# Queries of three batches projected in the expert phase instead of at the start of attention, with the opening items of that phase reordered

**Profiler page.** How to read it: one execution, slowest core, us unless ns; L and a number is a source line. 1 busy time by engine, 2 the same in 40 slices (tenths; PEclk the granted TensorE clock), 3 DMA queues, 4 the chain that set the end, 5 groups by cost and what they waited for, 6 DMA issues and landing times. The chain is left out here.

```text
span 2755.0 us, 39694 instructions
## 1 busy us (share of the span) xinstructions
PE 2203.2 (80%) x13714; PEld 1654.7 (60%) x13714; DVE 1752.8 (64%) x3807; ACT 1188.0 (43%) x1683; POOL 581.6 (21%) x547
## 2 busy tenths in 40 slices
PE   5898729994999679999999968999718919629992
PEld 4433519993533368888888853332508908419992
DVE  4697348875799347778787745774526746626663
ACT  3476316651277435454545433665214403224440
POOL 4111243425211120000000011000342263151114
PEclk8799769997999789999999986999758959859996
DMA  4432017633522034545454533220016231053213
GB/s 144 147 100 73 16 67 248 229 130 107 143 76 60 8 117 143 176 130 169 135 176 145 171 99 79 59 57 19 6 59 217 92 77 52 14 191 101 100 53 101
DMA packets 187712, 295.21 MB, mean 107 GB/s; under 512 B 25040, under 2 KB 105449, under 8 KB 187552
## 3 DMA queue, kind: packets, MB, share of 16 engines
q1 hardware_dynamic: 179872, 274.65, 32.3%
q0 software_dynamic: 7680, 18.52, 2.4%
HBM read 238.28 MB, written 55.31 MB: 107 GB/s over the span
## 5 line engine op out<-in xcount | busy, mean ns | idle before, releaser
L846 ACT ACTIVATE att_probs<-att_ST 128x1024 f32<-128x1024 f32 x384 | 378.2, 1023 | 203.8 <-PE att_ST L707 100.8
L807 DVE TENSOR_REDUCE att_M<-att_SA 128x1 f32<-128x512 f32 x512 | 318.7, 683 | 75.2 <-PE att_SA L692 73.2
L692 PE MATMUL att_SA<-att_Ks,att_Qs 48*128 48x512 f32 x768 | 285.1, 520 | 37.5 <-DMA att_Qs<-qparts 22.5
L692 PEld LDWEIGHTS att_SA<-att_Ks,att_Qs 48*128 48x128 f32 x768 | 116.1, 196 | 208.6 <-DVE att_M L807 110.8
L81 PE MATMUL experts_Y<-matrices_W_high,experts_hT_high 128*128 128x256 f32 x768 | 227.5, 296 | 1.8 <-DVE experts_hT_low L76 1.7
L707 PE MATMUL att_ST<-att_Qs,att_Ks 50*128 50x512 f32 x768 | 187.8, 466 | 46.9 <-DMA att_Qs<-att_mT 22.9
L83 PE MATMUL experts_Y<-matrices_W_high,experts_hT_low 128*128 128x256 f32 x768 | 215.1, 280 | 0.0
L82 PE MATMUL experts_Y<-matrices_W_low,experts_hT_high 128*128 128x256 f32 x768 | 214.9, 280 | 0.0
L744 PE MATMUL att_O<-att_probs,att_Vg 128*32 128x512 f32 x1536 | 211.6, 624 | 1.6 <-ACT att_probs L846 1.6
L76 POOL TENSOR_TENSOR matrices_W_low<-matrices_raw,matrices_W_high 128x2048 fp32r<-128x2048 f32 x29 | 133.8, 4614 | 367.2 <-ACT matrices_W_high L1808 367.2
L803 DVE CUSTOM_DVE_ANT_0 middle_spread<-att_SA,middle_pen 128x512 bf16<-128x512 f32 x256 | 161.5, 687 | 77.0 <-PE att_SA L692 63.4
(11 more groups left out here) (415 smaller groups left out, 5762.2 us busy)
## 6 DMA issues: line engine op xcount, KB each, us to landing
gated_raw<-in_w_gated SPq DMA_DIRECT2D x136, 384.0 KB, 4.2
matrices_raw<-in_L_ffn_w SPq DMA_DIRECT2D x32, 1024.0 KB, 6.4
gated_comb<-comb SPq DMA_DIRECT2D x128, 256.0 KB, 3.6
matrices_raw<-in_L_ffn_W SPq DMA_DIRECT2D x16, 1024.0 KB, 7.1
qparts<-att_probs SPq DMA_DIRECT2D x48, 256.0 KB
att_Ks<-kparts SPq DMA_DIRECT2D x96, 128.0 KB, 2.8
att_Qs<-qparts SPq DMA_DIRECT2D x96, 128.0 KB, 3.3
kparts<-att_probs SPq DMA_DIRECT2D x32, 256.0 KB
```

Of the source, the lines that this page charges most:

```text
L692: nc.tensor.matmul(SA[:, slot, :], Qs[rows, g, j2, qt * P:(qt + 1) * P], Ks[rows, g, j2, :], start=True, stop=True).then_inc(sa_ready, 1)
L807: ins = nc.vector.tensor_reduce(M[:, G % 2, c:c + 1], SA[:, at % RING, :], AX.X, ALU.max)
L846: nc.scalar.activation(probs[:, kt % 2, j2], ST[:, j2], ACT.Exp).then_inc(exp_done, 1)
```

**Old kernel.**

| what | value |
|---|---|
| time, median of 3 (2751.02 to 2757.36) | 2751.5 us |
| time of the profiled execution | 2756.78 us |
| its span | 2755.0 us |
| mean granted TensorE clock | 0.879 |
| TensorE busy | 2203.2 us (80%) |
| VectorE busy | 1752.8 us (64%) |
| ScalarE busy | 1188.0 us (43%) |
| GpSimd busy | 581.6 us (21%) |
| one row-maximum operation on VectorE (L803, 128x512), mean of 256 | 687 ns |
| low part of the next matrices on GpSimd (L76, 128x2048), mean of 29 | 4614 ns |
| granted clock in the slice from 1653 to 1722 us | 0.6 |
| granted clock in the slices from 1033 to 1584 us | 0.9 |
| loads of keys for attention, issue to landing, median | 2.8 us |
| loads of queries for attention, issue to landing, median | 3.3 us |

**Computes.**

```
# layer 1, experts: for each expert e (2 shared, 32 routed, 8 picked for a token)
h = silu(xn @ w_gate[e].T) * (xn @ w_up[e].T) * weight[token, e]
x = x + h @ w_down[e].T
# layer 2, attention: queries from the new x, keys and values from the context
q = layernorm(x) @ Wq.T + bq ;  k = ctx @ Wk.T + bk ;  v = ctx @ Wv.T + bv
x = x + softmax(mask(q k.T / 4)) v @ Wo.T + bo
```

**Change tried.**

- Queries of batches 0, 1 and 2 become side items of the expert phase, at units 29 and 33 of the batch after. The last batch's two queries are still projected in attention, behind the 6th and 12th leading score. Logits, routing, routing weights and the turned x of the batch before move one unit earlier, mask tiles of unit 30 move to 28 and of 31 to 33 move one earlier.
- Ahead of the first unit, value and key items alternate, beginning before the logits; the weights are loaded and split one by one, values' weights first; VectorE interleaves the routing of batch 0 with the keys' low parts.
- A key's high part comes straight from PSUM on ScalarE, and its low part from PSUM in one VectorE operation, (bank + bias) - high. GpSimd has no part in it.
- The query weights are scaled when they are split. The buffer `full` goes; the hidden product stays in `sil`.
- In attention, the ones of `Ks` are set group by group, and each group's keys and queries are loaded as soon as its ones are set.

```diff
+    TURN, LOGITS, ROUTE, COMB, CUT, LAST, QUERY = (4, 5), 7, 8, 19, 23, (26, 27), (29, 33)
+    ROWS, MASK = (12, 15, 18, 21), (28, 30, 31, 32)
+        if c and e in QUERY:
+            items.append(("query", c - 1, QUERY.index(e)))
-    first_items = [("turn", 0, 0), ("turn", 0, 1), ("logits", 0, 0)] + KI + [("comb", 0, 0)] + VI
+    mixed = [i for pair in zip(VI, KI) for i in pair]
+    first_items = mixed[:2] + [("turn", 0, 0), ("turn", 0, 1)] + mixed[2:3] + [("logits", 0, 0)] + mixed[3:10] + [("comb", 0, 0)] + mixed[10:]
...
+                def project_queries(item):
+                    _, b, m = item
+                    for h in range(2):
+                        freed(pe, ("last", b, h))
+                    s = slot(item)
+                    for kd in range(KD):
+                        mm = product(nc, SD[:, s, :], Wq[:, kd, m * P:(m + 1) * P], k.xnT[:, kd, b * S:(b + 1) * S],
+                                     kd == 0, kd == KD - 1)
+                    mm.then_inc(side_ready, 1)
...
-                    nc.scalar.activation(full[:, i % 2, :], SD[:, s, :], ACT.Identity, bias=bk[:, m:m + 1]).then_inc(side_free[s], 1)
-                    freed(act, item)
-                    nc.scalar.copy(hid.high[:, i % NHID, :], full[:, i % 2, :]).then_inc(k_high, 1)
+                    nc.scalar.activation(hid.high[:, i % NHID, :], SD[:, s, :], ACT.Identity, bias=bk[:, m:m + 1]).then_inc(k_high, 1)
...
+                def keys_low(item):
+                    _, b, m = item
+                    i, s = KI.index(item), at[item] % 2
+                    dve.wait_ge(k_high, i + 1)
+                    v.scalar_tensor_tensor(out=hid.low[:, i % NHID, :], in0=SD[:, s, :], scalar=bk[:, m:m + 1],
+                                           in1=hid.high[:, i % NHID, :].bitcast(F32), op0=ALU.add, op1=ALU.subtract
+                                           ).then_inc(side_free[s], 1)
...
+                    if what in ("key", "value") and item in first_items[first_items.index(("logits", 0, 0)):]:
+                        for _ in range(2 if stage < STAGES else 0):
+                            route(0, stage)
+                            stage += 1
...
                 if keyed:
...
+                    for g in range(NG):
+                        sp.wait_ge(ones_set, g + 1)
+                        load_stacks(sp, 0, g)
+                        if g == 0:
+                            sp.dma_start(w.bv[:], w.bv_src).then_inc(bv_loaded, 16)
+                    for s in range(KD):
+                        store(s)
                     place_maxima(0)
```

More of the change, by code:

```diff
@@ L448, in heads_attend_phase @@
         LEAD = 2 * UA + GH
[L449 to L451 removed]
+        ITEMS = 6
+        FIRST = 0 if keyed else 2 * ITEMS
+        ALL = KD if keyed else B * ITEMS
+        EVERY = LEAD // 6 if keyed else LEAD // (ALL - FIRST)
         SLOTS = 4
         QK = ("k", "q")
[L454 removed]
+        scale = {"k": 1.0, "q": 1.0 if rope or keyed else DH ** -0.5}
         bias, tabs = w.bias, w.tabs
@@ L519, in item_behind @@
             q, after = divmod(n, EVERY)
-            return FIRST + q if after == EVERY - 1 and FIRST + q < B * ITEMS else None
+            return FIRST + q if after == EVERY - 1 and FIRST + q < ALL else None
         def load_stack(eng, stack, source, order, sem, b, g):
@@ L528, in load_stack, with load_stacks @@
                                   ).then_inc(sem[g], 16)
[L530 to L533, removed]
+        def load_stacks(eng, b, g):
+            for i in range(0 if keyed else 2):
+                eng.wait_ge(stored[i], 16 * 2 * (b + 1))
             load_stack(eng, Ks, k.kparts, ((0, 0, 2), (2, 0, 1)), k_loaded, b, g)
-        def load_queries(eng, b, g):
             for i in range(2):
[L538 to L541, removed]
+                if keyed and b == B - 1:
+                    eng.wait_ge(stored[i], 16 * 2)
+                elif not keyed:
                     eng.wait_ge(stored[2 + i], 16 * 2 * (b + 1))
             load_stack(eng, Qs, k.qparts, ((0, 0, 1), (1, 0, 2)), q_loaded, b, g)
-        def load_stacks(eng, b, g):
-            load_keys(eng, b, g)
-            load_queries(eng, b, g)
         with nc.Block() as block:
@@ L645, in last_items @@
                 def last_items(p):
-                    for i in range(p - BANKS, p):
+                    for i in range(max(p - BANKS, 0), p):
                         taken(i)
@@ L873, in take @@
                     nc.scalar.copy(parts.high[:, i % SLOTS], full[:, i % 2, :]).then_inc(high_ready, 1)
-                if not rope:
+                if not rope and not keyed:
                     act.wait_ge(bias_scaled, 1)
-                for p in range(B * ITEMS):
+                for p in range(ALL):
                     take(p)
-                for i in range(SLOTS):
-                    act.wait_ge(stored[i], 16 * 2 * (B * ITEMS // SLOTS if keyed else B))
+                for i in range(KD if keyed else SLOTS):
+                    act.wait_ge(stored[i], 16 * 2 * (1 if keyed else B))
                 for T in range(NGB * TPB):
@@ L914, in low @@
                     low_part(nc.gpsimd, parts[:, s % SLOTS], full[:, s % 2, :]).then_inc(low_ready, 1)
-                if not rope:
+                if not rope and not keyed:
                     nc.gpsimd.tensor_scalar(q_bias[:], bias["bq"][:], scale["q"], None, ALU.mult).then_inc(bias_scaled, 1)
-                nc.gpsimd.memset(Ks[:].bitcast(F32), 1.0).then_inc(ones_set, 1)
+                for g in range(NG):
+                    nc.gpsimd.memset(Ks[:, g].bitcast(F32), 1.0).then_inc(ones_set, 1)
                 if layer == 0:
                     nc.gpsimd.memset(zero[:], 0.0).then_inc(zero_set, 1)
-                for s in range(ITEMS if keyed else SLOTS):
+                for s in range(0 if keyed else SLOTS):
                     low(s)
@@ L928, in _ @@
                     pool.wait_ge(bv_loaded, 16)
[L929 to L932, removed]
                 else:
@@ L936, in _ @@
                     pool.wait_ge(v_taken, 2)
[L937 to L940, removed]
+                for g in range(NG):
+                    copy_values(g)
+                for s in range(KD) if keyed else range(2 * SLOTS, 3 * SLOTS):
+                    low(s)
                 for G in range(NGB):
                     split_maxima(G)
[L943 to L947, removed]
                     if G == 0 and not keyed:
@@ L2020, in gated_phase @@
         side_free = [ph.sem(f"side_free{i}") for i in range(2)]
-        gate_loaded, kv_loaded, small_loaded = (ph.sem(n) for n in ("gate_loaded", "kv_loaded", "small_loaded"))
+        gate_loaded, small_loaded = ph.sem("gate_loaded"), ph.sem("small_loaded")
+        kv_loaded = [ph.sem(f"kv_loaded{i}") for i in range(3)]
+        q_high, q_stored, bias_scaled = ph.sem("q_high"), ph.sem("q_stored"), ph.sem("bias_scaled")
         kv_high, kv_split = ph.sem("kv_high"), ph.sem("kv_split")
-        k_high, k_low = ph.sem("k_high"), ph.sem("k_low")
+        k_high = ph.sem("k_high")
+        queries = Pair.of(ph, "queries", [P, S])
         k_stored = [ph.sem(f"k_stored{i}") for i in range(NHID)]
@@ L2069, in store_keys, with store_queries @@
                     sp.dma_start(k.kparts[heads, 0:DH, tokens], hid.high[:, i % NHID].bitcast(F32)).then_inc(k_stored[i % NHID], 16)
-                    sp.wait_ge(k_low, i + 1)
+                    freed(sp, KI[i])
                     sp.dma_start(k.kparts[heads, DH:2 * DH, tokens], hid.low[:, i % NHID].bitcast(F32)
                                  ).then_inc(k_stored[i % NHID], 16)
+                def store_queries(b, m):
+                    heads, tokens = slice(m * 8, (m + 1) * 8), slice(b * S, (b + 1) * S)
+                    sp.wait_ge(q_high, KD * b + m + 1)
+                    sp.dma_start(k.qparts[heads, 0:DH, tokens], queries.high[:].bitcast(F32)).then_inc(q_stored, 16)
+                    freed(sp, ("query", b, m))
+                    sp.dma_start(k.qparts[heads, DH:2 * DH, tokens], queries.low[:].bitcast(F32)).then_inc(q_stored, 16)
                 def load_matrices(u):
@@ L2119, in _ @@
                         store_weights(c + 1)
+                    if c > 1 and e in (0, 4):
+                        store_queries(c - 2, e // 4)
                     load_matrices(u)
                     load_weights(u)
+                for m in range(KD):
+                    store_queries(B - 2, m)
+                sp.wait_ge(q_stored, 32 * KD * (B - 1))
                 for i in range(NHID):
@@ L2193, in side @@
                     {"turn": turn, "last": turn, "logits": logits, "comb": turn_weights, "key": keys, "value": values,
-                     "mask": turn_mask}[item[0]](item)
+                     "query": project_queries, "mask": turn_mask}[item[0]](item)
                 def up(u):
@@ L2250, in hidden_high @@
                             act.wait_ge(k_stored[i], 32 * len(range(i, len(KI), NHID)))
```

(82 more changed lines are left out.)

77 lines of the change are left out of this document (29 added, 48 removed).

**Estimate beforehand.** The prediction took TensorE to bound the expert loop and attention's start to lie wholly on the path. It summed 2751.5 - 29 (attention) + 8.5 (loop) - 2 (ahead of the first unit) = 2729 us, range 2718 to 2741.

**Effect.** Change in run time: -0.45%.

The changed kernel takes 2742.79 us (median of 5 runs, 2740.82 to 2744.18) against 2757.36 us of the kernel before (5 runs, 2751.02 to 2757.81): ratio 0.9955, 95% interval 0.9941 to 0.9970, that is 0.45% faster. The forecast was 2729 us, with 2718 to 2741 as its range, so the result lies just beyond the slow end of the range. The forecast gain was 22.5 us, from the median then known, and the measured one is 14.6 us.

A forecast was written before the change was run, and what follows sets the result against it.

The forecast's parts named there:

- The start of attention: First projection to first exponentials, 67.3 us before: queries already in HBM save 29 us, all on the path.
- The expert loop: TensorE binds the loop; six query items at 1.42 us each add 8.5 us.
- ScalarE and VectorE have room beside them: Expert loop: both engines were said to have room beside the six added query items on TensorE.
- Ahead of the first unit: Before the first expert unit: earlier start, routing perhaps 2 us shorter, held banks stopping TensorE; gain taken as 2 us.
- the matrices' low parts come last: Ahead of the first unit: the matrices' low parts come at the end; no size of its own.
- The base: Whole kernel before the change: 2751.5 us, from which the forecast sum starts.
- The rival named for a slower end: Attention saving shrinks to 8 us at low clock, routing costs 10 us ahead of units: 2762 us; chance of slower 0.03.

**Why the prediction was wrong.**

**The start of attention: right, a little small.** The forecast was 29 us less, by queries already in HBM, fewer projections among the leading scores, and no stores to wait for ahead of the exponentials. It measured 31.9 us: 14.8 up to the first row maximum, 7.2 in the 36 leading maxima, 9.9 from there to the first exponentials. The main cause of the faster kernel is this: the projections of three batches' queries, and the stores and loads that the scores and the exponentials waited for, no longer stand at the start of attention. With the queries of three batches projected in attention again and only the first batch's moved, the start took 57.7 us instead of 41.2: the first part stayed, the other two came back. In the first part the first load of queries is issued 5.5 instead of 20.4 us after the last turned activations. That comes from the queries that lie ready in HBM, from the ones set group by group and from the new order of the loads together; the keys' first load, which waits for ones alone, came 2.8 us sooner. No run parts these.

**The expert loop: the step that failed.** The forecast had six query items at 1.42 us, 8.5 us in all, "ScalarE and VectorE have room beside them", and put the new places of the logits, the mask tiles and the queries at nothing. The items' own price was right (1.37 us, the unit with the second query of a batch measured 5.55 us against 4.18). But the loop grew by 15.9 us. Room on VectorE is not the point: an item needs the PSUM bank of the item two before, and where that holds turned activations, VectorE frees it at the end of the following unit. The change put a mask tile and the first query two units behind the turned activations whose banks they need, where three units had been kept before (5.14 us instead of 4.47, 6.32 instead of 5.55, three times each: 4.3 us). It put the logits one unit nearer to the turned activations that they read: 3.7 us more in three batches, 2.2 of them the waits, 1.5 the granted clock, which fell to 0.57 and 0.69 behind the logits in two batches and had fallen in one before. The rest of the 15.9 us is the five queries that lie in that stretch (6.9 us), one mask tile that moved into it (0.3 us) and 0.7 us in the second unit, which belongs to the new order ahead of the first. With logits, mask tiles and first query three units from the turned activations that hold their bank or feed them, the loop took 588.2 us instead of 598.0, its units 4.47 and 5.55 us, and the kernel 2734.5 us. So the places, not the work, cost 6.5 us; nearly all of the rest, 3.1 us, is a clock that did not fall in that run, and may be chance.

**Ahead of the first unit: forecast 2 us less, measured 0.4 us more.** The forecast had items beginning sooner, the routing some 2 us shorter without GpSimd beside it, and banks that keys hold while VectorE routes. All three came: the first item that needs no x starts 4.2 us after the phase begins instead of 14.3, the routing takes 12.1 us with two keys' low parts in it instead of 13.1 without (one operation 0.29 us instead of 1.33), and TensorE stood still for 3.03 us for a bank whose key waited behind two long operations of the routing. What the forecast named ("the matrices' low parts come last") without a price is the end: the last item is now a key, whose low part and the first matrices' low part VectorE makes while TensorE idles for 2.43 us, and the first unit then ran at a granted clock of 0.66. With the old order put back there alone the stretch took 50.5 us, within the 50.1 to 52.4 us that the alternating order took in four kernels, so in this stretch the alternation is worth nothing that these runs can tell; in the unit behind the first it costs 0.7 us.

**The base.** The forecast was summed on 2751.5 us, the median of three runs; fifteen further runs had a median of 2757.1 us (2751.1 to 2759.9). Stages that no kernel here touched differ by up to 7 us between runs. Added from the measured stages, the two profiled executions differ by -31.9 + 15.9 + 0.4 + 0.5 and +1.4 from untouched stages, in sum the 13.8 us between their spans (2755.0 and 2741.2) but for rounding. So of the way from the forecast to the result, 7.4 us are the loop, 2.4 the stretch ahead of the first unit, and 5.9 the median of before that rose from 2751.5 to 2757.4; the larger gain in attention took 2.9 us off, and 1.0 us lies in the other stages.

**The rival named for a slower end** had the leading scores at the low clock for longer, and the routing between the keys costing 10 us ahead of the units. The scores did run at 0.50 in the changed kernel, but at 0.55 before too, and VectorE's 0.61 us from one maximum to the next, with hardly any idle time between them, set their pace between the projections, not the clock. The stretch ahead of the units grew by 0.4 us.

**What to carry to other kernels.**

In a loop where small items share two PSUM banks, ask of each new place not only what the item costs the bound engine but when its bank is freed, by whom and at which point of that engine's program: an item one unit too early cost half as much again as its own work or more (0.77 us on 1.37, 0.67 on 0.29). Work that stands alone at the start of a phase is worth moving into a loop that has a free engine even if the loop is bound by the same engine, when its true price at the start is the round trip and the buffer it holds: the start of attention got 31.9 us shorter here for 8.2 us of matmuls in the loop. And judge such a change by the spans of its own stages: stages that were not touched differed by up to 7 us between single executions, half of what this change gained.

**What was not expected of the hardware.**

TensorE's granted clock stayed at 0.50 (1.2 GHz) through the 28 us of leading scores, a stretch in which the profile counts it busy for 26.80 us, and rose only a few microseconds after the exponentials' full set of matmuls had begun (1.00 from 1694 us on). So busy time in the profile doesn't tell whether the clock is high. The Trainium skill's page "TensorE: Matmul & The Clock Gate", section "What's actually happening", says that the low clock is the default and that activity lifts it. The 1.00 from 1694 us on, with TensorE counted busy for all of 22.00 us, agrees; the 28 us before it show that the profile's busy time can't be read as that activity. What kept the clock down there was not tried. In the other direction, a wait of 2.43 us ahead of the first expert unit was followed by 0.66 over the next 5 us. A wait of only 0.48 us ahead of the small logits matmuls was followed within a few us by 4 us at 0.50 to 0.69 in 7 of 12 cases over four kernels, and by no fall in the other 5.
